# ScalarE casts the attention output at the end of a tile's first slot, ahead of q's high part and the weight pieces

## What was changed

ScalarE's `attn_part(u - 2)` moves from the front of slot 1 (ahead of that slot's exponentials) to slot 0, right behind its exponentials. In program order it now stands ahead of q's high part (`q_high`) and of the high part of a weight piece (`w_high`) of slot 0. The instructions, their number and the semaphores stay.

```diff
                             w_scale(WO_STAGE, O_SPLIT[tt, h], wo_scaled)
-                        if h == 1 and past(u, 2):
-                            attn_part(u - 2)
                         if h == 2 and has_v:
                             q_square(v, Q_BANK[tt % 2], (tt + 1) % 2)
...
                         exponentials(i, h)
+                        if h == 0 and past(u, 2):
+                            attn_part(u - 2)
                         if first_group and (tt, h) == (0, 2):
                             v_part(T - 1, 0)
```

## What the kernel has to compute

```python
q = rmsnorm((hidden @ q_proj_w.T).reshape(B, Q, 32, 128).transpose(0, 2, 1, 3), q_norm_w)
k, v = jnp.repeat(k, 4, axis=1), jnp.repeat(v, 4, axis=1)        # k normed like q
scores = jnp.einsum('bhqd,bhkd->bhqk', q, k) * scale + attention_mask
attn = jax.nn.softmax(scores, axis=-1)
out = jnp.einsum('bhqk,bhkd->bhqd', attn, v)
x = x + out.transpose(0, 2, 1, 3).reshape(B, Q, 4096) @ o_proj_w.T
...
```

## Where the time went without the edit

| what | value |
|---|---|
| time, median of 3 runs | 491.42 us (490.75 to 491.83) |
| profiled execution: its own time, and its span | 491.9 us, 490.0 us |
| TensorE busy (matmul) | 454.3 us, 93% |
| VectorE busy | 404.5 us, 83% |
| ScalarE busy | 261.5 us, 53% |
| GpSimd busy | 252.1 us, 51% |
| chain that ended last, by engine | VectorE 37%, TensorE 25%, issue 21%, ScalarE 10%, GpSimd 3% |
| mean granted TensorE clock | 0.983 |

### One profiled run, no edit

The page is one execution under the profiler, slowest core; times in us unless marked ns, Lnnn a source line. Parts: engine busy times, 40 slices in busy tenths (PEclk is TensorE's granted clock), DMA queues, the critical chain, the costliest instruction groups (busy, mean ns, idle before and its releaser), DMA issues.

```text
span 490.0 us, 8642 instructions
## 1 busy us (share of the span) xinstructions
PE 454.3 (93%) x2129; PEld 204.8 (42%) x2129; DVE 404.5 (83%) x970; ACT 261.5 (53%) x562; POOL 252.1 (51%) x326
## 2 busy tenths in 40 slices
PE   4799999998889999999999999999999999796994
PEld 1255555444334444444444444444444444333442
DVE  5976664467888999999889999989999989887687
ACT  1344453357555665666666566566665666643211
POOL 5733332236656565566666656656555665643110
PEclk9999999999989999999999999999999999988898
DMA  7961002003998998899979888888788896665302
GB/s 239 361 205 54 0 7 79 1 1 83 176 172 161 164 179 165 173 176 176 183 173 172 159 174 173 177 176 173 167 169 174 165 179 127 121 117 107 65 1 86
DMA packets 180518, 68.70 MB, mean 140 GB/s; under 512 B 167632, under 2 KB 167760, under 8 KB 180368
## 3 DMA queue, kind: packets, MB, share of 16 engines
q1 hardware_dynamic: 180496, 68.45, 66.5%
HBM read 26.22 MB, written 1.05 MB: 56 GB/s over the span
## 4 chain that ended last, share of the span: by engine, by line
DVE 37%; PE 25%; issue 21%; ACT 10%; POOL 3%; DMA 1%; DVEq 1%; ACTq 1%; POOLq 0%; SPq 0%
DVE stage L943 15%; DVE ring L938 9%; PE scores L324 7%; PE o_proj L460 4%; PE o_proj L324 4%; PE pv L324 3%; ACT stage L678 3%; ACT w_parts L600 3%; ACT attnT L690 3%; DVE w_parts L772 2%; DVE inv_total L931 2%; PE q_proj L324 2%; PE scores L428 2%; DVE acc L954 1%; DVE total L928 1%
## 5 line engine op out<-in xcount | busy, mean ns | idle before, releaser
L1190 POOL TENSOR_SCALAR stage<-ring,inv_total 128x512 f16<-128x512 f32 x128 | 96.7, 755 | 139.5 <-DVE inv_total L931 139.5
L683 ACT ACTIVATE ring<-ring,neg_max 128x512 f32<-128x512 f32 x128 | 92.3, 721 | 134.2 <-DVE neg_max L938 134.0
L943 DVE SCALAR_TENSOR_TENSOR stage<-ring,inv_total,stage 128x512 f16<-128x512 f32 x128 | 106.8, 834 | 14.1 <-POOL stage L1190 14.1
L428 PE MATMUL scores<-kT,qT 128*128 (+1 forms) x384 | 103.6, 381 | 2.1 <-DVE normed L792 2.1
L460 PE MATMUL o_proj<-w_parts,attnT 128*128 128x512 f16 x384 | 93.2, 395 | 10.4 <-DVE attnT L772 9.1
L938 DVE CUSTOM_DVE_ANT_0 ring<-scores,mask 128x512 f32<-128x512 f32 x128 | 88.0, 687 | 13.5 <-PE scores L428 8.8
L444 PE MATMUL pv<-ctx_mem,vals 128*128 128x512 f16 x384 | 93.0, 379 | 1.7 <-DMA ctx_mem<-stage 1.7
L1135 POOL TENSOR_TENSOR w_parts<-stage,w_parts 128x512 f16<-128x512 f32 (+1 forms) x68 | 78.7, 1157 | 1.0 <-issue 1.0
L460 PEld LDWEIGHTS o_proj<-w_parts,attnT 128*128 128x128 f16 x384 | 36.3, 101 | 66.6 <-DVE attnT L772 19.8
L428 PEld LDWEIGHTS scores<-kT,qT 128*128 128x128 f16 x384 | 37.6, 98 | 47.2 <-DVE normed L792 2.4
L444 PEld LDWEIGHTS pv<-ctx_mem,vals 128*128 (+1 forms) x384 | 37.4, 98 | 47.1 <-issue 2.4
(11 more groups left out here) (98 smaller groups left out, 503.1 us busy)
## 6 DMA issues: line engine op xcount, KB each, us to landing
stage<-in_wq SPq DMA_DIRECT2D x36, 256.0 KB, 3.6
stage<-in_wo SPq DMA_DIRECT2D x32, 256.0 KB, 3.7
stage<-in_wk SPq DMA_DIRECT2D x8, 256.0 KB, 6.2
ctx_mem<-stage SPq DMA_TRANSPOSE x128, 3.3
stage<-in_wv SPq DMA_DIRECT2D x4, 256.0 KB, 5.4
ring<-in_wv SPq DMA_DIRECT2D x4, 256.0 KB, 7.6
acc<-in_x SPq DMA_DIRECT2D x1, 1024.0 KB, 10.1
stage<-in_ctx SPq DMA_DIRECT2D x1, 1024.0 KB, 5.2
```

Of the source, the lines that this page charges most:

```text
L428: last = nc.tensor.matmul(S[h][:], qT[:, tt, a, h * P:(h + 1) * P], kT[:, s, b * TB:(b + 1) * TB, ds(g, 1), :].rearrange("p t o k -> p t ( ...
L683: nc.scalar.activation(ring[:, h], ring[:, h], ACT.Exp, bias=neg_max[:, h:h + 1], scale=-1.0, accum_out=total[:, h:h + 1]).then_inc(exp_re ...
L943: nc.vector.scalar_tensor_tensor(probs[:, h, LO], ring[:, h], inv_total[:, h:h + 1], probs[:, h, HI], ALU.mult, ALU.subtract).then_inc(p_l ...
L1190: nc.gpsimd.tensor_scalar(probs[:, h, HI], ring[:, h], inv_total[:, h:h + 1], 1.0, ALU.mult, ALU.mult).then_inc(p_hi, 1)
```

## Expected

VectorE was taken to pace units of about 10.6 us; 0.19 us less waiting, 0.14 lost again in p_low, about 0.06 us kept a unit, 1.7 us in all: 489.7 us, 8 times in 10 between 486.6 and 491.8.

## Measured

Slower: a run takes 0.78% more time than it did.

The change makes the kernel slower: 495.99 us median (493.93 to 497.17) against 491.30 us (490.75 to 492.40) of the kernel before, six runs of each; the ratio is 1.0078, 95% interval 1.0057 to 1.0099. That is outside the forecast range, and on the other side. The profiled execution took 495.77 us, its span is 493.9 us.

The account below looks back on a forecast made before the run.

Parts of the forecast that it names:

- VectorE paces the steady units: Steady groups: VectorE, working nearly without a break, sets the unit of about 10.6 us, not TensorE, which waits for attn_low.
- The cast's operand is ready, it starts a microsecond earlier, and q's high part has slack: ScalarE, slot 0: the attention cast can start 1.03 us earlier; q_high slips half a microsecond, with almost two microseconds' slack.
- Up to 0.19 us of waiting goes from in front of attn_low: VectorE ahead of attn_low: at most 0.19 us of waiting goes per unit, 5.3 us in about 28 units.
- p_low moved into w_low loses in proportion: VectorE's p_low beside GpSimd's weight piece: started 0.19 us earlier, it loses 0.14 us again, by the ratio 0.31 in 0.52.
- The sum: Per steady unit: of the 0.19 us of waiting removed, 0.14 is lost again; about 0.06 us kept, 1.7 us in all.
- The weight piece comes perhaps 0.05 us later: GpSimd's weight piece, which waits for ScalarE's w_high: it starts no earlier, perhaps 0.05 us later.
- The way to the other side: Later w_high delays GpSimd's weight piece over 0.1 us, stretching p_low or delaying probabilities; 0.04 us a unit, 492.5 us; slower 0.11.

## Looking back

### Why the prediction was wrong

The cause of the slower time: the change puts the attention cast ahead of the weight piece's high part on ScalarE, so GpSimd's low part of that piece, w_low, starts later. Against VectorE's work it is 0.07 us later in three units of four, and 0.22 to 0.24 us in the fourth, where GpSimd waits 0.20 us for the piece. VectorE's low part of the probabilities, p_low, does not end sooner than 0.53 us behind w_low's end, so the delay goes through to VectorE. A unit of the steady groups grows from 10.64 to 10.75 us. With the earlier cast kept, and the weight piece cast as early as before the change, the kernel took 492.55 us, ratio 1.0011 (0.9988 to 1.0034); with the weight piece as late as in the change, but q's high part where it was, 495.82 us, ratio 1.0076 (1.0051 to 1.0101); the change itself has 1.0078. With w_low cut to 32 of its 512 columns, p_low took 0.74 us, and the kernel 482.88 us with the change and 484.16 us without it: the earlier cast then costs nothing.

- *VectorE paces the steady units.* Right in both traces as against TensorE: TensorE, which took 10.33 us a unit where it was the whole chain (with w_low cut to 32 columns), waited for attn_low. But the path through a unit led over GpSimd's w_low too: 0.07 us more ahead of it made most units 0.08 us longer, 10.71 us in place of 10.63.
- *The cast's operand is ready, it starts a microsecond earlier, and q's high part has slack.* Right. With q's high part a microsecond later the kernel was no slower (ratio 1.0011).
- *Up to 0.19 us of waiting goes from in front of attn_low, and VectorE gains it less what it gives back.* The wait went (0.17 to 0.19 us in most units, 0.32 to 0.34 in the first of a group), the gain did not come. In the kernel before, p_low already ended 0.54 us behind w_low, and with attn_low earlier and the weight piece cast as early as before it still did, at 0.56. The chain of waits ran through ScalarE's three casts to attn_low, as that was the last semaphore to come; it does not see an instruction that is held while it runs. The binding event was w_low, and it showed only as a p_low of 1.06 us instead of 0.75.
- *p_low moved into w_low loses in proportion, 0.31 us for 0.52 of overlap, so 0.14 of the 0.19 us and not all.* This is the step that failed. The loss is not a share of the overlap: p_low is held until w_low is through, and an earlier start is lost whole. With the weight piece early and attn_low early, p_low took 1.25 us where it had taken 1.06: the whole 0.19 us. The ratio came from one length of overlap; the same row read by its end (269.33 - 268.79 = 0.54) against a second unit, where p_low took 0.90, would have told the two apart: there too it ended 0.56 us behind w_low, and 0.34 us of overlap cost it 0.15 us, not the 0.20 of the ratio. The Trainium skill, "SBUF — State Buffer", section "Who interferes with whom", says that a VectorE instruction with two inputs in SBUF and a GpSimd instruction that reads SBUF exclude each other, the later one blocked until the earlier is done. These traces agree in that p_low's end follows w_low's end and not its own start, by 0.53 to 0.56 us in all 29 pairs of either kernel; that is 0.20 us less than the 0.74 that p_low takes alone.
- *The sum: 0.19 less 0.14, about 0.06 us a unit kept.* It does not add up as it stands: 0.31 / 0.52 of 0.19 us is 0.11, and 0.14 comes out only if the 0.05 us by which the weight piece may come later is counted as overlap too; 0.19 less 0.14 is 0.05. None of this decides the sign: nothing was kept.
- *The weight piece comes perhaps 0.05 us later.* The size was near for three units of four (0.07), too small for the fourth (0.22 to 0.24). The sum has it as a little more overlap at most. Since all of it goes through to VectorE, it made the sign: its mean over four units is 0.11 us, as much as the unit grew.
- *The way to the other side: the weight piece's high part holds back w_low by more than 0.1 us and stretches p_low; 0.04 us lost a unit, 492.5 us.* This was the mechanism, though a delay of 0.07 us was already enough for it. Its size was 0.11 us a unit, 2.5 us in 23 units; slower had been given a chance of 0.11.

What stays open: 1.4 of the 3.9 us between the two profiled spans lie outside the 23 steady units, most of it in the last group, where one output projection took 4.45 us instead of 2.76 after a wait of 3.21 us. The wait alone does not decide that, as another of the same trace waited 3.30 us and took 2.76. It was not tried whether the change makes such projections likelier.

### What to carry to other kernels

A chain of waits is built from semaphores; an instruction that another engine blocks while it runs stands in it as a long one, not as waiting: here as 1.06 us in place of 0.75. So before a wait is taken away, look at the instruction behind it: if one operation has two lengths, line its ends up with those of the other engines, and see whether a start or an end is what is fixed. And when a cast is moved ahead of others on an engine with time to spare, ask of each cast that it delays what else runs beside the instruction that reads its result.

### What the runs showed of the hardware

- GpSimd is held too where it comes second. With w_low of slot 0 cut to 32 columns, w_low of slot 2 started at 271.18, while p_low ran (270.81 to 271.55), and took 1.40 us, 0.24 more than its 1.16.
- VectorE's attn_low, which takes one of its inputs from PSUM, took 0.69 us in the kernel before, though it ran wholly beside w_low (267.67 to 268.36, w_low 267.63 to 268.79). In the last units, where no w_low ran beside it, it took 0.68 to 0.69 us.
- The block does not cost p_low all of its own length: it ended 0.54 us behind w_low where it takes 0.74 alone, 0.20 us less. Whether p_low had done part of its work by then, or w_low lets go before its recorded end, the traces do not show.
